# A rewritten attention stage: scores two batches ahead, a float32 transposed maximum, one bank for preparation, biases through the output

## The chip, the cores and the metric

One core of a Trainium2 chip runs the whole program. The metric is the device time of one execution in microseconds; of the kernel before, three timed runs and one profiled execution are given.

## What is computed

x and ctx are 32 x 128 x 128 in float32 (batches, positions, channels). The model is one gated cross-attention block and one gated mixture of experts:

```python
x = x + tanh(g_xattn) * xattn(layernorm(x), ctx, ctx)
x = x + tanh(g_ffn) * ffn(layernorm(x))

def xattn(q, k, v):                    # 16 heads of 8 channels
    q, k = rope(q), rope(k)
    Q, K, V = heads(q @ Wq.T + bq), heads(k @ Wk.T + bk), heads(v @ Wv.T + bv)
    attn = softmax(Q @ K.T / sqrt(8))
    return merge(attn @ V) @ Wo.T + bo

def ffn(x):                            # 8 experts, hidden 352, top 2
    xn = rms_norm(x) * scale
    ids, c = top2(xn @ w_router.T), softmax(...)
    return x + sum over the two experts of c * (val * silu(gate)) @ w_down
```

## The kernel before

The program is written engine by engine; each engine runs its own list in order, and semaphores join them. It has two stages. In the first, the batches go through attention and the router, and each row is scattered to a slot of its expert in DRAM. In the second, 72 tiles of 128 rows go through the experts, and results are scattered back and added.

Batches come in chunks of four (`CH`). A chunk is prepared at once, 512 columns wide: layer norm (`statistics`, `power` on GpSimd, `normalise` on ScalarE), transpositions of x and ctx, rotation (`rotate_q` on VectorE, `rotate_k` on GpSimd), projections (`project`, `project_v`). To keep float32's precision with bf16 products, q and k are split into three bf16 parts: `high` (ScalarE), `remainder` (VectorE), `middle` (ScalarE), `low` (GpSimd). SyncE stacks the parts by 12 DMAs into `qs` and `ks`, where a head's contraction has 62 rows.

For each batch b the scores are computed twice. `scores` gives them with queries on partitions, in four groups of four heads (g = 0 to 3, bank g % 2); `maximum` reduces each group on VectorE to the negated row maximum. That is transposed by TensorE (`transpose_maximum`), copied to `mTs` and written by two DMAs (`maxima`) as two more rows of `qs`. `scores_by_key` then gives the scores with keys on partitions and the maximum already subtracted, `exponent` takes the exponential from PSUM, and `weighted_values` multiplies with the values, which have a column of ones for the sum. `heads_out`, `heads_by_query`, `sums`, `divide`, `transpose_attended`, `attended`, `project_out` and `add_attention` bring the result back to rows and into `x_sb`.

The router's steps of a chunk follow one and two chunks later: `statistics2`, `power2`, `scales2`, `rows`, `transpose_rows`, `rows_transposed`, `router`, `take_scores`, the choice of experts (`choose_*`), `positions` (prefix sums on TensorE), `take_positions`, `place_*`, `scatter`.

Each engine's loop is written out by hand for eight batches (u = 0 to 7, j the loop's index, prv, nxt and second the neighbours) and runs as a hardware loop. In it `scores` are one batch ahead. The transposed maximum is split first (`split_maximum`: a bf16 cast and the bf16 rest, 16 numbers a partition each) and transposed as 32 columns of bf16. The PSUM banks are: scores 0 and 1, scores by key 2 and 3, weighted values and transposed heads both in 4, small results in 5, preparation of x, q, v and router rows in 6 (`PA`), of ctx and k in 7 (`PB`). Router scores and positions share bank 1 with the scores, so `scores` waits for `take_scores` and `take_positions` once a chunk.

Of the kernel before, what the change touches and what calls it, by code (L numbers as in the profile page):

```python
# [15 lines left out]
BF16 = mybir.dt.bfloat16  # L16
# [10 lines left out]
CH = 4  # L27
# [18 lines left out]
RW = 132  # L46
PAD_ROW = 2 * B * S
# [25 lines left out]
def later(j, u, k):  # L73

    return j + (u + k) // 8, (u + k) % 8


def inside(j, u):

    return not isinstance(j, int) or 0 <= 8 * j + u < B  # L80


def flamingo(nc, x, ctx_in, gates, consts, wqk, bqk, wv, bvb, wo, bob, nscale, wr, wup, wdn, tokrow, out):
    ctx = ExitStack()
    with ctx:
# [3 lines left out]
        def sem(name):  # L89
# [17 lines left out]
        wv_sb, bv_sb = sb("wv_sb", [128, 128]), sb("bv_sb", [128, 128])  # L107
        wo_sb, bo_sb = sb("wo_sb", [128, 128]), sb("bo_sb", [128, 128])
# [18 lines left out]
        nmx = sb("nmx", [128, NH])  # L127
        mh = sb("mh", [128, 2 * NH], BF16)
        nmx_halves = nmx[:, :].rearrange("p (h i) -> p h i", h=2)
        mh_parts = mh[:, :].rearrange("p (h part i) -> p h part i", h=2, part=NMAX)  # L130
        mTs = sb("mTs", [2 * NH, 2, S], BF16)
# [49 lines left out]
        NW1, NW2 = 5, 5  # L181

        w_in, w2_in, zeroed, cast = sem("w_in"), sem("w2_in"), sem("zeroed"), sem("cast")
        chunk_in = [sem("chunk_in0"), sem("chunk_in1")]
# [4 lines left out]
        pe_xT, pe_qk, pe_v, pe_nT, pe_r, pe_pos = map(sem, ("pe_xT", "pe_qk", "pe_v", "pe_nT", "pe_r", "pe_pos"))  # L189
        a_tg, a_xh, a_xT, a_hi, a_mid, a_exp, a_aT, a_xn, a_nT, a_e = map(  # L190
            sem, ("a_tg", "a_xh", "a_xT", "a_hi", "a_mid", "a_exp", "a_aT", "a_xn", "a_nT", "a_e"))
        d_max, d_mh, d_m, d_mT, d_rc, d_on, d_x1, d_q, d_r1, d_v = map(
            sem, ("d_max", "d_mh", "d_m", "d_mT", "d_rc", "d_on", "d_x1", "d_q", "d_r1", "d_v"))
# [6 lines left out]
        p_gbo, p_rs, p_k, p_lo, p_xb, p_rs2, p_rr = map(  # L200
            sem, ("p_gbo", "p_rs", "p_k", "p_lo", "p_xb", "p_rs2", "p_rr"))
# [19 lines left out]
        def blocks(eng, body):  # L221

            body(0)
            with eng.Fori(1, B // 8 - 1) as j:
                body(j)
            body(B // 8 - 1)
# [3 lines left out]

        @block.sync
        def _(sp):
            def load(j, cc):

                c = 2 * j + cc
                if counts(2 * c - 2):
# [1281 lines left out]
```

## Time and profile before

| what | us |
|---|---|
| median of three runs | 539.39 |
| lowest, highest | 538.32, 549.19 |
| the profiled execution | 541.74 |
| its span, first to last instruction | 539.7 |

The span is what the profile explains; 2.0 us of the profiled execution lie around it, and the execution was 2.35 us above the median. TensorE was granted 0.835 of its full clock on the mean over the span. Weight loads of TensorE (PEld) run beside its products (PE). "issue" in a chain or a wait is time for which the profile shows no releaser.

### The profile page before, as it was taken

Reading aid. Unit: us, or ns where it says so; the run is one execution under the profiler, and the core shown is the slowest. Engines: PE = TensorE matmul, PEld = TensorE weight load, DVE = VectorE, ACT = ScalarE, POOL = GpSimd, SP = SyncE. Lnnn points to the kernel's source line nnn. Section 1 sums busy time; section 2 is a strip of 40 time slices with the busy share of each in tenths; the row PEclk is TensorE's granted clock in tenths of the full one; section 3 lists DMA queues with packets and bytes.
Section 4 is the critical chain, followed back from the end, with each engine's and each line's share of the span. In section 5 each row is a group of like instructions: output and inputs, shape, how many; then the busy total and the mean of one; then the engine's idle time right before and its main releaser. Section 6 shows DMA issues by size and latency. Waiting matters only on the chain.

```text
span 539.7 us, 13510 instructions
## 1 busy us (share of the span) xinstructions
PE 426.2 (79%) x3718; PEld 284.0 (53%) x3719; DVE 314.5 (58%) x1157; ACT 257.6 (48%) x570; POOL 211.1 (39%) x205
## 2 busy tenths in 40 slices
PE   1648888888987979888799841599999999999910
PEld 1314545445455545454454530378787778778700
DVE  4346577586686685867666434155555555555525
ACT  2406547366374473664634521255555555555400
POOL 2651222265183361651705137134444434444410
PEclk9959699796698995978955655599999999999975
DMA  5225346441241321411400002222212111211049
GB/s 149 72 67 141 85 126 183 120 126 51 70 125 44 87 77 39 110 49 32 129 3 27 18 16 91 61 63 59 56 54 57 56 55 55 58 55 42 24 162 304
DMA packets 53307, 43.19 MB, mean 80 GB/s; under 512 B 7646, under 2 KB 49888, under 8 KB 53264
## 3 DMA queue, kind: packets, MB, share of 16 engines
q1 hardware_dynamic: 48272, 33.77, 22.7%
q0 software_dynamic: 4416, 8.63, 5.0%
q8 instruction: 20, 0.33, 0.3%
q10 hardware_dynamic: 576, 0.27, 0.2%
q14 instruction: 23, 0.19, 0.1%
HBM read 18.58 MB, written 11.75 MB: 56 GB/s over the span
## 4 chain that ended last, share of the span: by engine, by line
PE 46%; issue 23%; POOL 13%; DVE 6%; DMA 5%; ACT 3%; SPq 1%; POOLq 0%; DVEq 0%; ACTq 0%
PE bank L1432 9%; POOL slots_dram L435 9%; PE bank L1410 8%; PE bank L1412 8%; PE bank L1422 4%; PE bank L1197 3%; DMA yl<-result_dram 2%; PE bank L1198 2%; PE bank L1242 2%; PE bank L1402 2%; PE bank L1229 2%; POOL parts L408 1%; ACT pt L559 1%; POOL rs L391 1%; PE bank L1216 1%
## 5 line engine op out<-in xcount | busy, mean ns | idle before, releaser
L504 POOL DMA_INDIRECT result_dram<-ys,yi x72 | 70.3, 977 | 107.6 <-ACT ys L686 104.5
L559 ACT ACTIVATE pt<-bank 128x512 f32<-128x512 f32 x128 | 76.3, 598 | 52.9 <-PE bank L1229 51.9
L778 DVE TENSOR_REDUCE nmx<-bank 128x4 f32<-128x512 f32 x128 | 85.1, 678 | 11.9 <-PE bank L1216 7.1
L1128 DVE TENSOR_TENSOR hh<-sg,bank 128x352 f32<-128x352 f32 x72 | 37.5, 521 | 56.4 <-PE bank L1412 46.5
L435 POOL DMA_INDIRECT slots_dram<-xr,slu x64 | 62.2, 972 | 18.0 <-issue 17.7
L1432 PEld LDWEIGHTS bank<-wf_sb,hT 128*128 128x128 f32 (+1 forms) x432 | 56.8, 190 | 20.8 <-issue 16.7
L1432 PE MATMUL bank<-wf_sb,hT 128*128 (+1 forms) x432 | 60.7, 276 | 1.8 <-DVE hT L1138 1.8
L1242 PE MATMUL bank<-pt,v 128*9 128x128 f32 x1024 | 56.9, 309 | 4.5 <-ACT pt L559 3.4
L1216 PE MATMUL bank<-ks,qs 62*128 62x128 bf16 x512 | 45.3, 247 | 15.7 <-DMA ks<-parts 6.3
L1410 PE MATMUL bank<-wf_sb,xT 128*128 x144 | 56.3, 473 | 0.0
L686 ACT ACTIVATE ys<-bank,yc 128x128 f32<-128x128 f32 x72 | 26.4, 367 | 60.9 <-PE bank L1432 56.1
L1412 PE MATMUL bank<-wf_sb,xT 128*128 x144 | 55.1, 464 | 0.0
L408 POOL TENSOR_TENSOR parts<-r,parts 128x512 bf16<-128x512 f32 x16 | 18.6, 1168 | 84.9 <-ACT parts L552 84.9
L1229 PE MATMUL bank<-qs,ks 64*128 64x128 bf16 x512 | 44.7, 244 | 4.6 <-DMA qs<-mTs 4.6
L1216 PEld LDWEIGHTS bank<-ks,qs 62*128 62x128 bf16 x512 | 25.9, 105 | 34.6 <-issue 17.4
L1137 DVE COPY hT<-bank 128x256 f32<-128x256 f32 x72 | 30.6, 424 | 21.9 <-PE bank L1422 21.9
L1229 PEld LDWEIGHTS bank<-qs,ks 64*128 64x128 bf16 x512 | 27.2, 106 | 23.8 <-issue 15.7
L678 ACT ACTIVATE sg<-bank 128x352 f32<-128x352 f32 x72 | 33.4, 463 | 9.7 <-PE bank L1410 5.7
L670 ACT ACTIVATE xT<-bank,ns_sb 128x128 f32<-128x128 f32 x72 | 26.1, 362 | 21.9 <-PE bank L1402 21.1
L1412 PEld LDWEIGHTS bank<-wf_sb,xT 128*128 128x128 f32 x144 | 27.9, 194 | 15.8 <-issue 1.0
L1422 PE MATMUL bank<-con,hh 128*128 128x128 f32 (+1 forms) x216 | 35.5, 272 | 0.0
L545 ACT ACTIVATE parts<-bank,bqk_sb 128x512 bf16<-128x512 f32 x16 | 11.0, 687 | 50.5 <-PE bank L1198 50.5
(149 smaller groups left out, 728.0 us busy)
## 6 DMA issues: line engine op xcount, KB each, us to landing
qs<-parts SPq DMA_DIRECT2D x48, 128.0 KB
ks<-parts SPq DMA_DIRECT2D x48, 128.0 KB
xs<-slots_dram SPq DMA_DIRECT2D x72, 66.0 KB, 1.8
yl<-result_dram SPq DMA_DIRECT2D x8, 512.0 KB, 5.6
wf_sb<-in_wup SPq DMA_DIRECT2D x8, 352.0 KB, 3.3
x_sb<-in_x SPq DMA_DIRECT2D x8, 256.0 KB, 2.9
ctx_sb<-in_ctx_in SPq DMA_DIRECT2D x8, 256.0 KB, 3.4
out<-x_sb SPq DMA_DIRECT2D x8, 256.0 KB, 4.4
```

What stands on the lines that cost most here:

```text
L435: nc.gpsimd.indirect_dma_start(out=slots_dram, out_offset=bass.IndirectOffsetOnAxis(ap=slu[:, cc, k, kk:kk + 1], axis=0), in_=xr[:, cc, k, ...
L504: nc.gpsimd.indirect_dma_start(out=result_dram, out_offset=bass.IndirectOffsetOnAxis(ap=yi[:, r:r + 1], axis=0), in_=ys[:, r, :], in_offse ...
L559: nc.scalar.activation(pt[:, 4 * g:4 * g + 4, :], STB[g % 2][:, :].rearrange("p (h s) -> p h s", h=4), ACT.Exp, scale=SCORE_SCALE).then_in ...
L778: nc.vector.tensor_reduce(nmx[:, at:at + 4], SB[g % 2][:, :].rearrange("p (h s) -> p h s", h=4), AX.X, ALU.max, negate=True).then_inc(d_ma ...
L1128: nc.vector.tensor_tensor(hh[:, r % 2, :], sg[:, r % 2, :], bank[2 * (r % 2) + 1][:, 0:H], ALU.mult)\
L1216: last = mm(SB[g % 2][:, k * S:(k + 1) * S], qs[row:row + ROWS, cc, i, t0:t0 + S], ks[row:row + ROWS, cc, i, t0:t0 + S], start=True, stop= ...
L1229: last = mm(STB[g % 2][:, k * S:(k + 1) * S], ks[row:row + 64, cc, i, t0:t0 + S], qs[row:row + 64, cc, i, t0:t0 + S], start=True, stop=True)
L1242: last = mm(PVB[32 * k:32 * k + DK + 1, g * S:(g + 1) * S], v9[:, u // CH, u % CH, 4 * g + k, :], pt[:, 4 * g + k, :], start=True, stop=True)
L1410: mm(bank[2 * (r % 2)][:, 0:H], xT[:, r % 2, :], wf_sb[:, bass.ds(w + H, H)], start=True, stop=True)\
L1412: mm(bank[2 * (r % 2) + 1][:, 0:H], xT[:, r % 2, :], wf_sb[:, bass.ds(w, H)], start=True, stop=True)\
L1422: last = nc.tensor.transpose(bank[5][0:w, 128 * n:128 * n + 128], hh[:, r % 2, 128 * n:128 * n + w], ident)
L1432: last = mm(bank[6 + r % 2][:, 0:D], hT[0:wide, r % 2, 128 * n:128 * n + 128], wf_sb[0:wide, bass.ds(w + 2 * H + n * D, D)], start=(n == 0 ...
```

## The change

The first stage is written anew; the experts' stage keeps its code.

- The hardware loops of the first stage are gone: each engine's list is written for all 32 batches.
- `scores(b + 2)` are computed in batch b, `transpose_maximum(b + 1)` early in batch b; `nmx` has two buffers.
- The maximum is transposed in float32, as 16 columns, and split after it from PSUM (`maximum_high`, `maximum_low`), 16 partitions by 128. `mTs` is laid out so that the two DMAs each write one row in both halves of `qs`.
- Transposed heads get bank 6 (`HB`), which also takes router scores and positions. All preparation (x, ctx, q, k, v, router rows) goes through bank 7 (`PR`) in turn, spread over the four batches of a chunk, for chunk c + 2.
- The value bias and the output bias become one row, bv @ Wo + bo, computed once (`bop`) and added by a product with one row in `project_out`. `values` is now a ScalarE copy; GpSimd's `add_bias` is gone.
- The opening is new: constants and weights come over two queues, k's parts of chunk 0 are stacked from ScalarE's queue, the token table is loaded first, and `keep_warm` issues 24 and later 12 products of 512 columns that nothing reads.

```diff
-        SB, STB, PVB, SMALL, PA, PB = bank[0:2], bank[2:4], bank[4], bank[5], bank[6], bank[7]
-        heads_ps = PVB[:, :].rearrange("p (h d) -> p h d", h=NH)
-        mT_ps = SMALL[0:2 * NH, 256:320].bitcast(BF16)
+        SB, STB, PVB, SMALL, HB, PR = bank[0:2], bank[2:4], bank[4], bank[5], bank[6], bank[7]
+        heads_ps = HB[:, :].rearrange("p (h d) -> p h d", h=NH)
+        mT_ps = SMALL[0:NH, 256:384]
...
+            def maximum_high(b):
+                dve.wait_ge(pe_mT, b + 1)
+                if b >= 2:
+                    dve.wait_ge(m_in[b % 2], 32 * (b // 2))
+                nc.vector.tensor_copy(mTs[:, b % 2, 0, :], mT_ps).then_inc(d_mh, 1)
+            def maximum_low(b):
+                dve.wait_ge(d_mh, b + 1)
+                nc.vector.tensor_tensor(mTs[:, b % 2, 1, :], mT_ps, mTs[:, b % 2, 0, :], ALU.subtract).then_inc(d_mT, 1)
...
+            def project_k(n, ps):
+                pe.wait_ge(p_k, n + 1)
+                if n >= 2:
+                    pe.wait_ge(d_rq, n + 1)
+                if n >= 3:
+                    pe.wait_ge(a_nT, n - 2)
...
             def project_out(b):
                 pe.wait_ge(a_aT, b + 1)
-                mm(SMALL[:, D:2 * D], onT[:, :], wo_sb[:, :], start=True, stop=True).then_inc(pe_o, 1)
+                mm(SMALL[:, D:2 * D], ones[0:1, :], bop[:, :], start=True, stop=False)
+                mm(SMALL[:, D:2 * D], onT[:, :], wo_sb[:, :], start=False, stop=True).then_inc(pe_o, 1)
...
             def positions(c, b):
                 pe.wait_ge(d_mb, c + 1)
-                pe.wait_ge(d_max, min(4 * (b + 1), 4 * B) if isinstance(b, int) else 4 * (b + 1))
+                pe.wait_ge(d_on, min(b, B))
...
+            for b in range(B + CH + 1):                  # TensorE's list
+                c, u = b // CH, b % CH
+                if real(b):
+                    scores_by_key(b, 0)
+                    scores_by_key(b, 1)
+                if real(b + 2):
+                    scores(b + 2, 0)
+                if real(b + 1):
+                    transpose_maximum(b + 1)
+                if real(b - 1):
+                    heads_by_query(b - 1)
...
```

Each engine's new list follows the same batches. In a chunk, preparation on TensorE stands so: `project_v(c + 1)` and `positions(c - 2)` in the first batch (u = 0), both transpositions of c + 2 in the second, `project_q(c + 2)` and `transpose_rows(c - 1)` in the third, `project_k(c + 2)` and `router(c - 1)` in the fourth.

The order on TensorE in a batch that prepares nothing. Names: L1216 and L1229 of before, L1123 and L1136 of after are `scores` (banks 0, 1) and `scores_by_key` (banks 2, 3); L1242 and L1149 `weighted_values`; L1251 and L1166 `heads_by_query`; L1259 and L1173 `transpose_maximum`. Before, second batch of a chunk, from its last weighted values of the batch ahead:

```order
L1242 MATMUL bank4<-pt,v9 9x128 x8
L1216 MATMUL bank1<-ks,qs 128x128 x4
L1251 MATMUL bank4<-con,oT 128x128 x4
L1216 MATMUL bank0<-ks,qs 128x128 x4
L1216 MATMUL bank1<-ks,qs 128x128 x4
L1229 MATMUL bank2<-qs,ks 128x128 x4
L1229 MATMUL bank3<-qs,ks 128x128 x4
L1265 MATMUL bank5<-con,on 128x128
```

After, the start of the second batch of a chunk on the same engine:

```order
L1136 MATMUL bank2<-qs,ks 128x128 x4
L1136 MATMUL bank3<-qs,ks 128x128 x4
L1123 MATMUL bank0<-ks,qs 128x128 x4
L1173 MATMUL bank5<-con,nmx 16x128
L1166 MATMUL bank6<-con,oT 128x128 x4
L1123 MATMUL bank1<-ks,qs 128x128 x4
L1149 MATMUL bank4<-pt,v9 9x128 x4
L1136 MATMUL bank2<-qs,ks 128x128 x4
L1077 MATMUL bank7<-con,xh 128x128 x4
```

The scores by key now come first, the heads' transposition goes to bank 6 instead of the bank of the weighted values, and the maximum's transposition stands ahead of it instead of near the end of the batch.

On TensorE in the fourth batch of a chunk, around `project_k` (L1103, L1104; it stood as L1197, L1198 in a chunk's first batch) after the change:

```order
L1149 MATMUL bank4<-pt,v9 9x128 x4
L1136 MATMUL bank2<-qs,ks 128x128 x4
L1103 MATMUL bank7<-ka,wqk_sb 128x512
L1104 MATMUL bank7<-kb,wqk_sb 128x512
L1149 MATMUL bank4<-pt,v9 9x128 x4
L1136 MATMUL bank3<-qs,ks 128x128 x4
L1123 MATMUL bank0<-ks,qs 128x128 x4
L1178 MATMUL bank5<-con,on 128x128
```

What moved: the projection stood behind `transpose_maximum`, ahead of two groups of weighted values; now it stands between the first and the second group, ahead of the scores by key of the fourth.

## Rows read from the trace of the kernel before

**Rows 1.** Busy time of each engine by stage of the program; columns in the head row.

```profile
...
41.20:305.36 264.16, 226.94 (x2545) 134.34 (x2538) 182.83 (x652) 145.69 (x290) 103.45 (x93) 0.81 0.30 83
...
341.12:539.70 198.58, 169.83 (x1008) 133.47 (x1008) 102.15 (x376) 95.29 (x248) 70.33 (x72) 0.93 0.26 78
```

**Rows 2.** The same view, four batches of one chunk, cut at scores_by_key(b, 0).

```profile
...
215.16:222.74 7.58, 7.24 (x90) 4.29 (x86) 6.48 (x23) 4.24 (x8) 3.02 (x3) 1.00 0.32 83
222.74:229.15 6.41, 4.73 (x80) 2.57 (x73) 6.02 (x21) 5.16 (x11) 5.31 (x6) 1.00 0.46 132
229.15:236.60 7.45, 6.66 (x82) 4.45 (x84) 4.96 (x25) 5.38 (x12) 4.49 (x5) 0.93 0.32 90
236.60:250.48 13.88, 11.40 (x104) 6.76 (x103) 8.08 (x28) 5.08 (x11) 3.75 (x3) 0.67 0.00 1
```

**Rows 3.** Timeline, one maximum: copy, SP issue of its two DMAs, first product using it.

```profile
...
226.40 0.20 DVE L798 COPY mTs<-bank 32x128 bf16<-32x128 bf16 x1
...
226.63 1.36 SPq L281 DMA_DIRECT2D qs<-mTs  x2
...
229.15 0.41 PE L1229 MATMUL bank<-qs,ks 64*128 64x128 bf16 x8 [0.57 <-DMA qs<-mTs]
```

**Rows 4.** Chain of waits through the longest batch: start, us, what.

```profile
...
242.94 1.02 DVE mh L790
...
245.19 0.68 DVE qb L747
...
246.63 2.00 PE bank L1197 x2
```

**Rows 5.** Groups by line and shape, 180 to 250 us; mean ns stands after "busy".

```profile
...
L778 DVE TENSOR_REDUCE nmx<-bank 128x4 f32<-128x512 f32 x31 | 20.6, 676 | 0.1
L559 ACT ACTIVATE pt<-bank 128x512 f32<-128x512 f32 x31 | 18.5, 599 | 10.5 <-PE bank L1229 10.3
...
L567 ACT ACTIVATE oT<-bank 128x512 f32<-128x512 f32 x8 | 4.8, 597 | 7.2 <-PE bank L1242 7.2
...
L790 DVE TENSOR_TENSOR mh<-nmx,mh 128x16 bf16<-128x16 f32 x8 | 3.0, 375 | 0.0
...
L574 ACT ACTIVATE onT<-bank 128x128 f32<-128x128 f32 x7 | 1.9, 275 | 3.2 <-PE bank L1265 2.8 <-issue 0.4
...
L811 DVE TENSOR_TENSOR on<-bank,rc 128x128 f32<-128x128 f32 x7 | 1.9, 279 | 0.0
...
L804 DVE RECIPROCAL rc<-bank 128x16 f32<-128x16 f32 x7 | 1.8, 255 | 6.1 <-PE bank L1251 6.1
...
L798 DVE COPY mTs<-bank 32x128 bf16<-32x128 bf16 x8 | 1.6, 203 | 1.1 <-PE bank L1259 1.1
L787 DVE CAST mh<-nmx 128x16 bf16<-128x16 f32 x8 | 1.5, 183 | 0.1
...
L766 DVE TENSOR_TENSOR v<-bank,bv_sb 128x512 f32<-128x512 f32 x2 | 1.4, 684 | 0.0
```

**Rows 6.** Timeline, steps of preparation on TensorE inside one chunk.

```profile
...
218.18 1.13 PE L1197 MATMUL bank<-ka,wqk_sb 128*128 128x512 f32 x2
...
219.14 1.02 PE L1198 MATMUL bank<-kb,wqk_sb 128*128 128x512 f32 x2
...
220.97 1.16 PE L1204 MATMUL bank<-wv_sb,cTs 128*128 128x128 f32 x8
...
232.72 1.06 PE L1287 MATMUL bank<-wr_sb,nTs 128*128 128x8 f32 x8
```

**Rows 7.** Timeline, opening: first scores and first maxima.

```profile
...
30.50 0.62 PE L1216 MATMUL bank<-ks,qs 62*128 62x128 bf16 x8 [4.07 <-DMA ks<-parts]
...
33.29 2.68 DVE L778 TENSOR_REDUCE nmx<-bank 128x4 f32<-128x512 f32 x4 [4.26 <-DMA tok_sb<-in_tokrow]
```

**Rows 8.** Timeline, closing: last batch's variance and last slot numbers.

```profile
...
317.48 1.67 POOL L422 TENSOR_TENSOR rs<-ve,mhalf 128x8 f32<-128x8 f32 x1 [17.94 <-DVE ve L840]
...
328.05 0.17 DVE L932 CAST slu<-slf 128x8 uint32<-128x8 f32 x1
```

More of the change, by code:

```diff
@@ L46 @@
 RW = 132
+NCA = 3 * 128
+WARM1, WARM2 = 24, 12
 PAD_ROW = 2 * B * S
@@ new lines, in stack_k_low, with maxima @@
+            def stack_k_low(n):
+                sp.wait_ge(a_mk, n + 1)
+                stack(n, 1, (1, 4))
+                sp.wait_ge(p_lk, n + 1)
+                stack(n, 1, (2,))
+            def maxima(b):
+                sp.wait_ge(d_mT, b + 1)
+                t0 = (b % CH) * S
+                for part in range(NMAX):
+                    row = ROWS + part
+                    sp.dma_start(qs[row:128:64, b // CH % 2, :, t0:t0 + S], mTs[:, b % 2, part, :])\
+                        .then_inc(m_in[b % 2], 16)
@@ L499, in send @@
+            scatter(NCH - 3, (2, 3))
+            power2(NCH - 1)
+            scatter(NCH - 2, range(CH))
+            scatter(NCH - 1, range(CH))
             def send(q):
@@ L586, in rows_transposed @@
-            def rows_transposed(j, cc):
-                c = 2 * j + cc
+                act.wait_ge(scattered[c % 2], 16 + 128 * (c // 2))
+                for k in batches:
+                    last = nc.scalar.activation(xr[:, c % 2, k, :, 0:D], x_sb[:, CH * c + k:CH * c + k + 1, :].to_broadcast([128, 2, D]),
+                                                ACT.Identity, bias=nb2[:, k:k + 1], scale=rs2[:, c % 2, 1, k:k + 1])
+                if CH - 1 in batches or c == NCH - 1:
+                    last.then_inc(a_xn, 1)
@@ L957, in _ @@
             nc.vector.memset(PVB[:, :], 0.0).then_inc(d_zero, 1)
+            shift(0)
+            statistics(1)
+            variance(1)
+            widen(1)
+            dve.wait_ge(c_in, 16 * NW0)
+            rotate_q(0)
+            remainder(0, 0, STB[0])
+            remainder(0, 1, STB[1])
+            shift(1)
             dve.wait_ge(w_in, 16 * NW1)
@@ L1077, in _ @@
-            choose_values(J, 1)
-            choose_experts(J, 1)
-            choose_masks(J, 1)
-            choose_sum(J, 1)
-            probabilities(J, 1, 0)
-            take_positions(J, 1)
-            probabilities(J, 1, 1)
-            place_rows(J, 1)
-            probabilities(J, 1, 2)
-            place(J, 1)
-            place_numbers(J, 1)
+                maximum(0, g)
+            maximum_high(0)
+            maximum_low(0)
+            shift(2)
+            for g in range(4):
+                maximum(1, g)
@@ L1369, in _ @@
-            blocks(pe, body)
-            J = B // 8 - 1
-            weighted_values(J, 7, 3)
-            positions(J, 0, B)
-            heads_by_query(J, 7)
-            transpose_attended(J, 7)
-            project_out(J, 7)
-            transpose_rows(J, 1)
-            router(J, 1, B)
-            positions(J, 1, B)
+                scores(0, g)
+            pe.wait_ge(d_bo, 1)
+            transpose_maximum(0)
+            for g in range(4):
+                scores(1, g)
+            pe.wait_ge(d_rq, 1)
```

1134 lines of the change are left out of this document (507 added, 627 removed).

## The prediction

> **What bounds the kernel now.** I read the stages first. From the first `scores_by_key` at 41.20 us to that of the last batch at 305.36 us lie 31 batches in 264.16 us [rows 1], 8.52 us each. The router and the experts behind them take 234.3 us more and keep their code. So the question is the pitch of a batch. Over that stage TensorE shows 226.9 us busy (its ends are modelled), VectorE 182.8, ScalarE 145.7, GpSimd 103.5, and the granted clock is 0.81: no engine is full, though VectorE at 5.9 us a batch is the highest that can be trusted. The reader should see this as a ring of waits, not as a full engine.
>
> Cutting one chunk at its four batches shows the ring [rows 2]: 7.58, 6.41, 7.45 and 13.88 us. The lightest, 6.41 us, ends on a DMA: the transposed maximum is copied at 226.40, SyncE issues its two transfers at 226.63, and the product that reads them starts at 229.15, 2.5 us after the issue [rows 3]. One batch of lookahead is too little: the last maximum, its split, transposition, copy and transfer all stand between two batches. The longest, 13.88 us, is another thing. There the preparation of a coming chunk meets the router's steps: the chain [rows 4] goes over a subtraction of 16 numbers that took 1.02 us, over the rotation of q (its second half 0.68) that stands on VectorE ahead of `take_positions`, and over a projection at half speed, 2.00 us for its first half where the other projection took 1.13 at 218.18 [rows 6]. The granted clock in this batch is 0.67; in the two that went fast it is 1.00 [rows 2].
>
> **The change part by part.**
>
> *A light batch (no preparation).* I walk it from the end of the last exponential of batch b-1, with hops of about 0.05 us. TensorE runs the last weighted values and the two score products, done at about 0.75, then the first of `scores(b+2)`, done at 0.95. VectorE: maximum 0.68, two copies of the transposed maximum of b+1 at 0.20 each, maximum 0.68, reciprocal 0.26, a gap of 0.1, division 0.28 [rows 5]: 0.95 + 2.40 = 3.35. Then the transposition of the attended batch (0.4), ScalarE's copy 0.28, and the last exponential 0.60 [rows 5]: 4.65, 4.8 with the hops. ScalarE's own load is less: four exponentials, the heads' copy and the attended copy, 4 x 0.60 + 0.60 + 0.28 = 3.3 [rows 5]. The maximum's transfer now fits: the copies end at 2.1, plus 0.2 and 2.5 [rows 3] is 4.8, just when the next batch asks for it. TensorE loses one of its concurrent pairs (scores 1 and scores 3 now stand alone) and gets a one-row product for the bias in each batch: 0 to 0.4 us. I take **5.2 us** (ends 4.7 and 5.7), against 6.41 for the lightest now.
>
> *Preparation, in a chunk of four batches.* It now stands inside the batches and TensorE runs in order, so I count all of it as path, at full speed. A projection is 218.18 to 220.16, 2.0 us, twice; values 1.2; router 1.1 [rows 6]. Three sets of four transpositions at 0.6 and the positions at 0.5 have no row of their own; the value products above them bound them (0 to 1.2 each). Sum 2 x 2.0 + 1.2 + 1.1 + 1.8 + 0.5 = 8.6 us. The one bank for preparation (bank 7) adds a wait: `project_k` stands behind ScalarE's copy of the router's rows, which comes after the heads' copy and two exponentials, so about 1.0 us once a chunk (0 to 2). A full chunk: 4 x 5.2 + 8.6 + 1.0 = 30.4 us, against 35.32 now [rows 2].
>
> *VectorE as the floor.* Its busy time in the chunk now is 6.48 + 6.02 + 4.96 + 8.08 = 25.54 us [rows 2]. Removed: the values with their bias, 0.684, which ScalarE takes; the cast and the subtraction, 4 x (0.183 + 0.375) [rows 5]. Added: a second copy, 4 x 0.203. That leaves 23.4 us, 5.9 a batch, below 30.4: it does not bound unless waits cut it up. The added copies read 16 partitions of PSUM and might take 0.17 to 0.375 each; the row of the copy is the nearest.
>
> The subtraction stands at a mean of 375 ns, and at 1.02 us where GpSimd was at its rotation [rows 4, 5]. Both its inputs are in SBUF; the new one reads PSUM and SBUF. The Trainium skill ("SBUF — State Buffer", Who interferes with whom) says that a VectorE instruction contends with a GpSimd instruction that reads SBUF only if two of its inputs are there, and then waits for the whole of it. The trace agrees for the old form. By that rule the new subtraction stays near 0.2 us; against it, at 0.375, VectorE would have 4 x 0.17 = 0.7 us a chunk more, which would still be hidden.
>
> GpSimd drops its bias addition, and SyncE's order per chunk stays: three stacks, maxima, six stacks, maxima, three stacks, with the loads in the third batch. What is queued behind SyncE's wait for a maximum is the stack of the next chunk; the last three of it go out in the chunk's second batch and are asked for in the third, two batches early. I cost this at nothing, since the next products come some 2.5 us after that issue; if it is late, it is 0 to 2 us a chunk. The unrolled loops drop register work between instructions: 0, a gain if anything.
>
> *Half speed.* All this is at full speed. The mean clock of the stage is 0.81, and half speed came where TensorE waited. The new order spreads preparation over four batches, so I charge 1 us a chunk (0 to 3): 31.4 us.
>
> *The stage.* Chunk 0 has no router work (its 1.1 + 0.6 + 0.5 and the wait of 1.0): 28.2. Chunks 1 to 5: 5 x 31.4 = 157.0. Chunk 6 has no q or k any more: 20.8 + 1.2 + 2.2 + 0.5 = 24.7. Three batches of chunk 7: 15.6 + 2.2 = 17.8. Together 227.7, a gain of 264.2 - 227.7 = **36.5 us**.
>
> *Opening.* The first scores waited for their stacks until 30.50, the first maxima for the token table until 33.29 [rows 7], the loop began at 41.20. The table now comes first, k's stacks go out on ScalarE's queue, and warm-up products raise the clock; but both projections of chunk 1, all scores of batch 1 and 12 warm-up products now stand ahead of the loop. First scores at about 30, maxima 3 us, transposition and transfer 3.5, rest of the warm-up 2: about 38. A gain of **3 us** (-2 to 8).
>
> *Closing.* From 317.48 to 328.05 the variance of the last batch becomes slot numbers [rows 8]. The order of these steps is kept, but choosing experts of chunk 6 moves from batch 31 behind it, onto this path: some eight small VectorE steps of 0.2, and the probabilities come after the last slot numbers. A loss of **2.5 us** (0 to 5). The experts keep their 198.6 us [rows 1].
>
> *Sum.* 541.74 - 36.5 - 3 + 2.5 = 504.7 us for the profiled execution (span 539.7 and 2.0 around it). It stands 2.35 above the median of the runs, so I predict **502 us**.
>
> **The rivals.**
>
> *A. The lookahead does more.* If a light batch takes 4.7 us and nothing runs at half speed, the stage loses 31 x 0.5 + 6 = 21.5 us more: 481 us. For it: ScalarE's 3.3 and VectorE's 5.9. Against: VectorE already has 5.9 a batch as a mean, so the heavy batches can't follow. 0.18.
>
> *B. In-order waits eat a part.* In a chunk's first batch `positions` waits for VectorE's `choose_sum`, behind four maxima and the choice, and the last weighted values of the batch, with ScalarE's next heads' copy, stand behind it: 2 us. Late stacks add 1. Over 5.5 chunks, 16.5 us: 519 us. For it: VectorE's 8.08 us in the one batch where such steps meet now [rows 2]. 0.22.
>
> *C. The ring only changes its name.* The maximum's transfer, or the exchange of one VectorE step for another, keeps the pitch at 8.5 us: only opening and closing move, 539 us. For it: 4.8 us for the transfer is as late as the batch. 0.09.
>
> *D. Slower: the one bank serialises.* Its seven uses a chunk (two transpositions, q, k, v, the router's rows, and again the next) each wait until ScalarE has copied (0.6 to 0.7) and VectorE taken the remainder (0.7), with TensorE's queue stopped behind. At 1.5 us each that is 10.5 us a chunk; over six chunks 63 us, at half speed in the thin stretches: 565 us. It decides once such waits exceed 6 us a chunk. Against: the uses are spread, at most two to a batch, with exponentials between. 0.06.
>
> **How the numbers follow.** The forecast has 0.45, A 0.18, B 0.22, C 0.09, D 0.06. The bounds of the unknown terms (light batch 4.7 to 5.7, half speed 0 to 3) put the forecast's own range at 485 to 518; 482 to 520 takes in most of A and all of B and leaves 2 in 10 out. About 2% is what a measurement of this kernel can tell from no change, 10.8 us. Faster by more than that: 0.45 + 0.18 + 0.22 = 0.85; within: 0.09; slower: 0.06.
>
> **What would show it.** In the changed profile: starts of the first `scores_by_key` of neighbouring batches 5 to 6 us apart in chunk 7 and 7 to 8 in chunks 1 to 5; the first of them near 38 us; its wait for the maximum's DMA short; the subtraction at 0.2 us; mean clock above 0.81. It is wrong if TensorE waits for long ahead of `positions`, `project_k` or the first scores of a chunk, if VectorE idles ahead of its maxima for over 1 us a batch, or if the expert stage moves.

## The result and the profile after

The changed kernel takes 534.25 us (median of 10 runs, 524.77 to 539.69); the kernel before, beside it, 539.69 us (10 runs, 538.32 to 549.19). The ratio is 0.976, 95% interval 0.967 to 0.985: faster, clear of noise, but a gain of 2% is not shown. The quotient of the two medians is 0.990, a gain of 5.4 us or 1%. I had predicted 502 us, in a range of 482 to 520. The profiled execution took 522.12 us (span 520.0, mean clock 0.878), 12.1 us less than the median. Its span is 19.7 us shorter than that of the kernel before. It is the fastest of the changed kernel's twelve executions on record, whose spans have a mean of 531.3 us, so what follows shows the change at its best. Ratios leave out runs more than 1.5% above the fastest of their kernel, which keeps a quarter of the changed kernel's and nearly all of the other's, so that a ratio can lie below the quotient of the medians, and for four kernels below, where too few runs were left, the medians stand alone.

First the stages. These are the attention stage, from the first `scores_by_key` to that of the last batch, and the experts, to be read beside the rows of before [rows 1]. The experts' row of before begins 1.76 us ahead of their first product (342.88), the one here with it, so the experts took 196.8 and 196.5 us from there. Columns: stretch and its length, busy time of TensorE, weight loads, VectorE, ScalarE and GpSimd, granted clock, DMA share, GB/s.

```profile
...
44.73:285.45 240.72, 226.16 (x2582) 134.22 (x2582) 168.13 (x595) 142.34 (x292) 94.01 (x81) 0.89 0.31 85
...
323.47:520.00 196.53, 169.66 (x1008) 133.34 (x1008) 102.09 (x376) 95.49 (x248) 70.40 (x72) 0.93 0.26 78
```

The stage went from 264.16 to 240.72 us: 23.4 less, where I expected 36.5. It is thin on VectorE (168.1 of 240.7) and full on TensorE (226.2). The same view, cut at the four batches of chunk 4, answers to [rows 2]; then come two batches of chunk 7.

```profile
...
171.73:179.32 7.59, 6.72 (x100) 4.44 (x97) 6.94 (x28) 5.79 (x13) 6.59 (x7) 1.00 0.44 118
179.32:185.47 6.15, 6.15 (x86) 3.86 (x83) 5.66 (x28) 3.77 (x9) 3.68 (x4) 1.00 0.43 122
185.47:194.83 9.36, 7.68 (x87) 4.14 (x83) 6.95 (x21) 5.83 (x12) 5.49 (x4) 1.00 0.08 26
194.83:205.57 10.74, 10.74 (x91) 5.68 (x87) 4.51 (x16) 4.61 (x9) 0.57 (x1) 0.68 0.12 29
```

```profile
...
274.85:280.16 5.31, 5.20 (x79) 3.06 (x75) 4.94 (x24) 2.94 (x6) 1.67 (x1) 1.00 0.02 5
280.16:285.45 5.29, 4.93 (x66) 2.81 (x63) 2.44 (x12) 4.68 (x10) 3.20 (x4) 1.00 0.10 30
```

A light batch takes 5.3 us, as predicted (5.2). In a full chunk the first batch stayed where it was (7.58, now 7.59), the third got longer (7.45, now 9.36), and the fourth, 10.74 us (13.88 before), shows TensorE busy all through at a mean clock of 0.68. What stands between the third and the fourth is in the timeline of chunk 4: start, length, engine, line, operation, and in brackets the idle time before it. First TensorE, then VectorE.

```profile
...
192.29 0.49 PE L1183 MATMUL bank<-wo_sb,onT 128*128 128x128 f32 x2
193.93 0.63 PE L1193 MATMUL bank<-con,xr 128*128 128x128 f32 x4 [1.15 <-issue]
194.49 0.41 PE L1149 MATMUL bank<-pt,v 128*9 128x128 f32 x8
...
195.61 1.12 PE L1166 MATMUL bank<-con,oT 128*128 128x128 f32 x4
...
198.28 2.07 PE L1103 MATMUL bank<-ka,wqk_sb 128*128 128x512 f32 x2
200.14 1.91 PE L1104 MATMUL bank<-kb,wqk_sb 128*128 128x512 f32 x2
```

```profile
...
192.49 0.68 DVE L734 TENSOR_REDUCE nmx<-bank 128x4 f32<-128x512 f32 x1
193.09 0.74 DVE L726 SCALAR_TENSOR_TENSOR r<-bank,bqk_sb,parts 128x512 f32<-128x512 f32 x1
193.74 0.34 DVE L762 SCALAR_TENSOR_TENSOR x_sb<-bank,tg,x_sb 128x128 f32<-128x128 f32 x1
...
202.84 0.69 DVE L734 TENSOR_REDUCE nmx<-bank 128x4 f32<-128x512 f32 x1 [4.28 <-PE bank L1123]
```

`transpose_rows` (L1193) writes the one bank for preparation, which VectorE's `remainder` of q (L726) still reads: 193.09 + 0.74 = 193.83, and TensorE starts at 193.93 after 1.15 us of nothing. The view gives "issue" as the releaser, since the wait is one of four in a row; VectorE's record tells which. The remainder itself stood behind the fourth maximum of its batch. The same 1.15 us are at 92.25, 126.04 and 160.07. Just behind, the clock falls to half: L1103 takes 2.07 us, where the same step took 1.13 at full speed [rows 6], and VectorE idles 4.28 us for the scores behind it.

A second stop is in chunk 6. SyncE first, then TensorE:

```profile
...
249.04 1.14 SPq L271 DMA_DIRECT2D qs<-mTs  x2
250.23 2.63 SPq L238 DMA_DIRECT2D ks<-parts  x3
```

```profile
...
254.84 0.39 PE L1123 MATMUL bank<-ks,qs 62*128 62x128 bf16 x4 [2.04 <-DMA ks<-parts]
```

The last three transfers of k's stack are queued behind the maximum's two. They are issued until 252.86, and the first scores of the next chunk wait 2.04 us for them (0.72 and 0.53 us at 152.56 and 186.41). A third stop, 0.87 us ahead of `positions`, stands in the first batch of chunks 3 to 5.

The opening, on TensorE:

```profile
...
33.57 0.41 PE L1123 MATMUL bank<-ks,qs 62*128 62x128 bf16 x8
...
39.49 5.30 PE L1070 MATMUL bank<-warm 128*128 128x512 bf16 x12
44.73 0.55 PE L1136 MATMUL bank<-qs,ks 64*128 64x128 bf16 x8
```

The first scores came 3.1 us later than before [rows 7], and the 12 warm-up products take 5.30 us, at half speed (the granted clock is 0.50 from 39.49 to 44.79), ahead of the loop: it starts at 44.73 instead of 41.20. The closing (GpSimd's power, then VectorE's last slot numbers):

```profile
...
297.72 1.67 POOL L399 TENSOR_TENSOR rs<-ve,mhalf 128x8 f32<-128x8 f32 x1 [6.51 <-DVE ve L780]
...
308.13 0.35 DVE L857 CAST slu<-slf 128x8 uint32<-128x8 f32 x1
```

That is 10.41 us between the starts, against 10.57 before [rows 8]. From the last batch's start to the first product of the experts it is 323.47 - 285.45 = 38.0 us, against 342.88 - 305.36 = 37.5.

### The profile page after: what moved, and what is told of

Same layout as the page of the kernel before. It is cut to its first block, busy times and chain, and to the rows that moved or that the text cites. A ratio compares the mean times of both kernels' runs of the same rounds, so it can differ in the third digit from the quotient of the medians.

```text
span 520.0 us, 13155 instructions
## 1 busy us (share of the span) xinstructions
PE 438.5 (84%) x3820; PEld 289.9 (56%) x3821; DVE 306.2 (59%) x1119; ACT 257.7 (50%) x578; POOL 205.4 (40%) x196
## 4 chain that ended last, share of the span: by engine, by line
PE 67%; DVE 11%; DMA 7%; issue 5%; SPq 4%; POOL 3%; ACT 2%; ACTq 1%; POOLq 0%; DVEq 0%
PE bank L1347 10%; PE bank L1325 9%; PE bank L1327 8%; PE bank L1149 5%; PE bank L1337 5%; PE bank L1123 4%; PE bank L1136 4%; DVE nmx L734 3%; DMA ks<-parts 3%; PE bank L1166 3%; POOL slots_dram L411 3%; DMA yl<-result_dram 2%; PE bank L1103 2%; SPq L238 2%; PE bank L1183 2%
## 5 line engine op out<-in xcount | busy, mean ns | idle before, releaser
L734 DVE TENSOR_REDUCE nmx<-bank 128x4 f32<-128x512 f32 x128 | 86.2, 681 | 60.6 <-PE bank L1123 60.1
L524 ACT ACTIVATE pt<-bank 128x512 f32<-128x512 f32 x128 | 72.6, 596 | 25.8 <-PE bank L1136 25.7
L1021 DVE TENSOR_TENSOR hh<-sg,bank 128x352 f32<-128x352 f32 x72 | 37.5, 521 | 56.7 <-PE bank L1327 46.4
L1347 PEld LDWEIGHTS bank<-wf_sb,hT 128*128 128x128 f32 (+1 forms) x432 | 56.8, 190 | 20.9 <-issue 16.8
L1123 PE MATMUL bank<-ks,qs 62*128 62x128 bf16 x512 | 53.8, 232 | 6.1 <-DMA ks<-parts 4.0
L1149 PE MATMUL bank<-pt,v 128*9 128x128 f32 x1024 | 55.1, 290 | 0.3 <-ACT pt L524 0.2
L1123 PEld LDWEIGHTS bank<-ks,qs 62*128 62x128 bf16 x512 | 32.0, 100 | 18.8 <-issue 5.4
L1136 PE MATMUL bank<-qs,ks 64*128 64x128 bf16 x512 | 41.3, 232 | 0.0
L1136 PEld LDWEIGHTS bank<-qs,ks 64*128 64x128 bf16 x512 | 23.4, 99 | 24.0 <-issue 22.3
L531 ACT ACTIVATE oT<-bank 128x512 f32<-128x512 f32 x32 | 19.0, 595 | 26.3 <-PE bank L1149 26.0
## 6 DMA issues: line engine op xcount, KB each, us to landing
yl<-result_dram SPq DMA_DIRECT2D x8, 512.0 KB, 5.6
```

What stands on the lines that cost most here:

```text
L524: nc.scalar.activation(pt[:, 4 * g:4 * g + 4, :], STB[g % 2][:, :].rearrange("p (h s) -> p h s", h=4), ACT.Exp, scale=SCORE_SCALE).then_in ...
L734: nc.vector.tensor_reduce(nmx[:, b % 2, at:at + 4], SB[g % 2][:, :].rearrange("p (h s) -> p h s", h=4), AX.X, ALU.max, negate=True).then_i ...
L1021: nc.vector.tensor_tensor(hh[:, r % 2, :], sg[:, r % 2, :], bank[2 * (r % 2) + 1][:, 0:H], ALU.mult)\
L1123: last = mm(SB[g % 2][:, k * S:(k + 1) * S], qs[row:row + ROWS, c % 2, i, t0:t0 + S], ks[row:row + ROWS, c % 2, i, t0:t0 + S], start=True, ...
L1136: last = mm(STB[g % 2][:, k * S:(k + 1) * S], ks[row:row + 64, c % 2, i, t0:t0 + S], qs[row:row + 64, c % 2, i, t0:t0 + S], start=True, st ...
L1149: last = mm(PVB[32 * k:32 * k + DK + 1, g * S:(g + 1) * S], v9[:, c % 2, b % CH, 4 * g + k, :], pt[:, 4 * g + k, :], start=True, stop=True)
```

## The experiments

Thirteen kernels ran. The changed kernel did not run beside them, the kernel before did, and its medians there were 537.1 to 540.2 us; so differences from 534.25 are between sessions. The number of runs counts the profiled one. Each chunk below is counted from first exponential to first exponential, and its time at half speed is read from the record of the granted clock.

**The warm-up alone.** `-WARM1, WARM2 = 24, 12` `+WARM1, WARM2 = 24, 0`

> The changed kernel without the 12 products of 512 columns that stand ahead of its loop (WARM2 = 0). In its profile they took 5.30 us, 39.49 to 44.79, at half speed, and the first scores_by_key started at 44.73. If they only delay the loop: first scores_by_key at 40 to 41, chunk 0 still about 26.6 us, and the time 4 us lower. Rival: they pay for themselves by raising the clock for chunk 0; then chunk 0 takes 29 us or more (it took 26.6 with no half speed) and the time is the same within 2 us.

Measured: 525.38 us (517.71 to 529.62, 4 runs), ratio to the kernel before 0.978 (0.972 to 0.984). The loop began 2.7 us earlier, and chunk 0 took 28.4 us (4.9 at half speed) instead of 26.6. So the 12 products cost 2.7 and return 1.8 us; the first scores don't come earlier without them. By median the kernel is 8.9 us faster, where I expected 4; the profile accounts for 0.9 of it in the opening and chunk 0. The mean time at half speed over all executions is 145 us, against 162 in the changed kernel. Why, no run shows. One thing against a simple rule: in chunk 6 TensorE waits 1.22 us for k's stack (253.46), and no fall follows.

**The order of the fourth batch.** In `u == 3`, `project_k` moves from ahead of `weighted_values(b, 1)` to behind `project_out(b - 1)`.

> project_k moved on TensorE from ahead of the second group of weighted values to behind project_out in a chunk's fourth batch; nothing else. Theory that the order costs: at 198.28 to 202.05 the projection held back the scores by key of group 3, and VectorE idled 4.3 us ahead of its third maximum; with the projection behind, it overlaps the maxima and the last exponentials: the fourth batch falls from 10.7 to 8 to 9 us in chunks 2 to 4, 10 us less in all. Rival, that the half speed sets it: the fourth batch stays over 10 us wherever the projection stands, because all of TensorE's work in it is slow, and the time changes by under 3 us.

Measured: 540.67 us (532.85 to 542.33, 10 runs), ratio 0.994 (0.989 to 1.000): not 10 us less, but 6.4 more than the changed kernel by median. At full speed the fourth batch takes 7.7 us so and 7.9 in the order of the change. So the order's own share is 0.2 us, and the fourth batches of 12.0 and 12.6 us that this kernel still has are those with 10 and 11 us at half speed. The theory fell.

**Products that nobody reads, to keep TensorE busy.** Four into the bank for preparation ahead of `transpose_rows`, behind its wait for the remainder, and, in another kernel, four into the heads' bank:

```
+                if u == 2 and there(c - 1) and c < NCH:
+                    keep_warm(HB, 4)
                 if u == 2 and there(c - 1):
                     transpose_rows(c - 1)
```

> Four products of 512 columns that nothing reads, in the place where TensorE waits 1.15 us for the router's rows in a chunk's third batch (ahead of transpose_rows, chunks 0 to 6), into the preparation bank. They take up to 0.85 us of the wait. If this wait is what lets the speed fall to half in the batches behind it (6.8 us at half in chunks 2 to 4, each beginning just behind that wait), the mean granted clock rises from 0.878 of the profiled run to 0.90 or more and the time falls by 5 to 10 us. If not, the clock stays and the time grows by 0 to 4 us.

> Four products of 512 columns that nothing reads into the heads' bank, which is free there, in the same 1.15 us wait, with no wait of their own (in the fill tried before, they stood behind the wait for the remainder, so the wait stayed 1.33 us and they came on top). The wait for the remainder stays as long; only TensorE is busy in it. If the clock follows TensorE's work: no fall behind the third batch in chunks 2 to 5, fourth batch 7.9 us, time 6 to 12 us lower. If the clock falls for another reason: falls stay, time unchanged.

Measured: 530.27 us (526.73 to 533.77, 4 runs; 0.982, 0.977 to 0.987) and 529.41 us (521.77 to 534.48, 4 runs). In the profiled run of the first the falls behind the third batch are gone in chunks 1, 3 and 5 (fourth batch 7.9 us), in that of the second in chunks 1 to 5; but half speed came elsewhere, 20.5 us of it in chunk 4 of the first, 8 to 10 us in the second batches of chunks 3 to 5 of the second. These three falls begin 2.4, 2.0 and 1.6 us behind the end of the stop of 0.87 us ahead of `positions` (139.84, 174.37, 208.89). So with one stop filled, half speed came behind another. The gain is 4 to 5 us.

**One batch ahead instead of two.** `scores(b + 2, g)` and `maximum(b + 2, g)` become `(b + 1, g)`, `transpose_maximum(b + 1)` goes behind `project_out`, and VectorE's two steps on it behind `add_attention`.

> The changed kernel with the lookahead taken back: scores one batch ahead, and the maximum's transposition behind project_out, its two copies behind add_attention, as before; the own bank for heads, the float32 transposition, the biases and the preparation stay. Theory that the lookahead is the gain: light batches of chunk 7 go from 5.3 to 6.4 us or more (6.4 was the lightest before) and the whole to 540 to 560. Rival, that the gain came from the banks and the spread preparation: light batches under 5.8 and the whole within 5 us of the changed kernel.

Measured: 671.38 us (670.52 to 672.25, 4 runs), ratio 1.246 (1.242 to 1.250), mean clock 0.72, and every batch from the second on at 11.4 to 14.1 us: far more than the 540 to 560 of the theory. The second batch of lookahead is what carries this order of TensorE: without it each batch stops for its maximum, up to 2.6 us for the transfer alone, and 297 of the 394 us from the first to the last exponential are at half speed. How much of the 137 us is wait and how much clock is not separated.

**The maximum split from SBUF, as before, with the new lookahead.** `split` (a cast and a subtraction) stands behind the fourth maximum on VectorE, ahead of `remainder` and `add_attention`, and the transposition is in bfloat16.

> One part undone: the maximum is again split on VectorE from SBUF (16 numbers a partition, twice) and transposed as 32 columns of bf16 with one copy behind it, the two-batch lookahead and the rest stay. VectorE gets two instructions of 0.17 us (up to 1.0 where GpSimd is at its rotation) and loses the subtraction from PSUM of 0.28. Theory that the float32 form is worth little beside the lookahead: within 3 us of the changed kernel. Rival, that the blocked subtraction was a cost: 4 to 8 us slower, with single subtractions of 1 us on the chain.

Measured: 564.55 us (564.38 to 567.68, 4 runs), ratio 1.052 (1.042 to 1.061): much more than either theory gave. VectorE and TensorE in its chunk 2:

```profile
...
133.98 0.17 DVE L742 CAST mh<-nmx 128x16 bf16<-128x16 f32 x1
134.19 0.18 DVE L744 TENSOR_TENSOR mh<-nmx,mh 128x16 bf16<-128x16 f32 x1
134.28 0.75 DVE L728 SCALAR_TENSOR_TENSOR r<-bank,bqk_sb,parts 128x512 f32<-128x512 f32 x1
```

```profile
...
135.13 1.08 PE L1199 MATMUL bank<-con,xr 128*128 128x128 f32 x4 [1.64 <-issue]
136.14 0.62 PE L1155 MATMUL bank<-pt,v 128*9 128x128 f32 x8
```

The two small steps push the remainder back by half a microsecond, and TensorE's stop ahead of `transpose_rows` grows from 1.15 to 1.64 us in each of four chunks. That is 2 us. With it goes a mean clock of 0.80, and the fourth batches of chunks 1 to 3 take 11.3 to 11.5 us. Other stops changed too: in chunk 0 the one ahead of `transpose_maximum` is 1.06 us instead of 0.56, with a fall right behind it, and one ahead of `positions` is 1.36 instead of 0.87. So the 30 us are those of all that the form of the maximum moves, and no single stop's.

**q's remainder earlier.** On VectorE, in the third batch:

```
+                if u == 2 and there(c + 2):
+                    remainder(c + 2, 0, PR)
                 if u == 2 and there(c + 3):
                     statistics(c + 3)
                 if real(b + 2):
                     maximum(b + 2, 3)
-                if u == 2 and there(c + 2):
-                    remainder(c + 2, 0, PR)
```

> VectorE's remainder of q (it reads the one preparation bank) moved ahead of the next chunk's statistics and the fourth maximum in a chunk's third batch; nothing else. In the changed kernel TensorE waits there 1.15 us ahead of transpose_rows until that remainder has ended (193.83 to 193.93). Theory that this wait, of the one bank, is what lets the clock fall behind it: TensorE waits 0 to 0.3 us, the falls behind the third batch of chunks 2 to 5 vanish, the fourth batch falls from 10.7 to 7.9 us, and the time is 8 to 12 us lower. Rival, that only the wait itself goes: 1 us a chunk, 6 us in all at most, and the falls stay.

Measured: 524.73 us (518.94 to 526.81, 4 runs), ratio 0.977 (0.968 to 0.986). By median that is 9.5 us less than the changed kernel, inside the theory's 8 to 12. The stop of 1.15 us and the fall behind it are gone: chunks 1 and 2 take 28.5 and 28.6 us, where they had 31.0 and 35.4, and the third batches 7.8 instead of 8.9 to 9.4. Then the stop for k's stack (2.32 us at 235.69) opens one long stretch at half speed. Over all executions the mean time at half speed is 156 us, against 162: most of what went behind the third batches came back elsewhere. Two windows of this run, in one view:

```profile
...
45.00:234.00 189.00, 183.98 (x2196) 110.82 (x2193) 146.87 (x514) 123.16 (x254) 81.75 (x68) 0.95 0.39 104
234.00:284.00 50.00, 48.15 (x422) 27.77 (x422) 22.58 (x83) 21.65 (x46) 17.14 (x17) 0.50 0.08 26
```

**Three edits together**: no second warm-up, the remainder early, and three products that nobody reads in the heads' bank ahead of `positions`.

> No warm-up ahead of the loop, the remainder of q early, and three products of 512 columns into the heads' bank ahead of positions, where TensorE waits 0.87 us for choose_sum in a chunk's first batch. If the parts add: 4 us of the opening and 8 to 12 us of the falls, so 510 to 518 us with a mean clock of 0.89 or more. If the falls move elsewhere when one wait is closed, as with the fill in the preparation bank: 522 to 530 us.

Measured: 509.02 us (503.40 to 513.34, 4 runs), ratio 0.943 (0.932 to 0.953). In its profile the wait for k's stack is the only long stop left in the loop behind chunk 0, and 30.7 us at half speed begin with it:

```profile
...
236.92 0.60 PE L1123 MATMUL bank<-ks,qs 62*128 62x128 bf16 x4 [2.02 <-DMA ks<-parts]
```

**k's stack ahead of the maximum.** On SyncE:

```
+                if u == 1 and there(c + 1):
+                    stack_k_low(c + 1)
                 if real(b + 1):
                     maxima(b + 1)
                 ...
-                if u == 1 and there(c + 1):
-                    stack_k_low(c + 1)
```

> One line moved on SyncE: in a chunk's second batch the last three transfers of k's stack go out ahead of the maximum's two, not behind them. In the changed kernel the first scores of the next chunk waited for that stack 0.72, 0.53 and 2.04 us (chunks 3, 4, 6 of the profiled run). Theory 1, the wait ends on the queue's order: the three waits go, the fall to half speed in chunk 6 goes with its 2.04 us, and the maximum's transfer comes 0.5 us later at no cost: chunk 6 at about 25 instead of 28.2 us, 4 to 6 us in all, about 529. Rival: the transfers are slow by themselves and land no earlier (same as the changed kernel, 534); or the maximum's delay shows ahead of the second pair of products of the batch, 0.5 us in each of seven chunks (3 us slower).

> The same move on SyncE, on top of the three edits together (no second warm-up, q's remainder ahead of the third maximum on VectorE, three products that nobody reads ahead of the positions). There the 2.02 us wait for k's stack in chunk 6 (at 236.92 us) was followed by 30.7 us at half speed, through chunk 7's first batch: chunks 6 and 7 took 33.5 and 24.0 us where at full speed they take about 26 and 20. Theory 1, that wait starts the fall: 8 to 11 us less, about 499 us. Rival: TensorE falls to half speed there anyway, with the pitch of chunk 6: 508 us as without the move.

> The kernel with the move on SyncE and without the three products that nobody reads; no second warm-up and q's remainder early stay. Theory 1, what slows the stage are the waits and these are gone by now, so that the products do nothing: equal within 3 us of the one with them. Rival: the products keep the clock up behind the wait for the positions (0.87 us in a chunk's first batch), and without them a fall of 3 to 7 us at half speed comes back in some chunks: 6 to 10 us slower.

Measured: alone on the changed kernel 521.50 us (511.29 to 524.25, 4 runs); on top of the three edits **502.97 us** (492.59 to 503.16, 4 runs); the same without the three idle products 503.77 us (498.73 to 512.96, 4 runs). The kernel before took 538.29 beside them. The waits for k's stack are gone in the profiles of the first two, all but one of 0.57 us in the third, and chunk 6's third batch takes 5.7 us in all three, where it had 9.9 in the changed kernel. Alone the move gave more by median than I expected (13 us, not 5), but its profiled execution has a span of 522.4 us, 2.4 more than the changed kernel's: chunk 6 went from 28.2 to 24.1, and more half speed came in chunks 1, 3 and 7. The maximum's delay shows once in the loop of the first, as 0.27 us, and not in the other two. Between the last two kernels there is no difference I can claim: with the stops gone, the idle products do nothing I can measure. Chunk 3 of the last one, four batches:

```profile
...
127.61:135.21 7.60, 6.73 (x101) 4.45 (x97) 6.93 (x28) 5.80 (x13) 6.61 (x7) 1.00 0.43 115
135.21:141.36 6.15, 6.15 (x87) 3.86 (x83) 5.68 (x29) 3.77 (x9) 3.70 (x4) 1.00 0.90 247
141.36:149.48 8.12, 7.55 (x87) 4.14 (x83) 6.12 (x19) 5.82 (x12) 5.48 (x4) 1.00 0.91 254
149.48:157.35 7.87, 7.81 (x91) 4.62 (x87) 5.15 (x19) 4.61 (x9) 0.58 (x1) 1.00 0.54 130
```

That is 29.7 us for a full chunk at full speed, where I had 30.4, and it still has the 0.57 us in its third batch and 0.87 in its first.

**The two moves alone, and four warm-up products.** The remainder early and k's stack early, with 12 products in the second warm-up as in the change, and with 4:

> The changed kernel with two edits only: on VectorE q's remainder stands ahead of the third batch's maximum, on SyncE the last three transfers of k's stack stand ahead of the maximum's two. The second warm-up's 12 products stay. Theory 1, TensorE's two stops in a chunk's third batch (1.15 us for the one bank for preparation, 0.5 to 2 us for k's stack) and the half speed that follows are what my sum lacked: all of the stage's missing 13 us, so 510 us, between the changed kernel (534) and that without the second warm-up (504). Rival: the two edits give only their own waits back, 6 x (1.15 + 0.5) + 1.5 = 11 us, 523 us.

> The same two edits with 4 products in the second warm-up in place of 12. Theory 1, at half speed each of the products takes 0.44 us of the path (12 took 5.30 us), and they buy back at most 1.8 us of chunk 0: 4 products cost 1.8 us and keep little, so within 2 us of the kernel with none (504). Rival: 4 of them are enough to lift the clock for chunk 0's first batch: 2 us faster than with none.

Measured: 515.01 us (507.36 to 518.73, 6 runs), ratio 0.946 (0.937 to 0.954), and 511.11 us (504.64 to 517.08, 6 runs), ratio 0.935 (0.929 to 0.942). The stage in the profiled runs of the kernel with 12, and of the one with none (503.77 us), a fence each:

```profile
...
44.45:275.07 230.62, 225.78 (x2582) 135.08 (x2582) 168.20 (x595) 141.96 (x292) 94.31 (x81) 0.88 0.33 90
```

```profile
...
41.84:261.62 219.78, 214.07 (x2582) 129.32 (x2582) 168.84 (x598) 141.79 (x293) 95.57 (x82) 0.95 0.35 95
```

The two moves took 19.2 us from the median (534.25 to 515.01), between my theory (24) and the rival (11). In the profiles they took 10.1 us from the stage (240.72 to 230.62), and the stops that went add up to 7.9 of it. The clock there did not rise, 0.89 and 0.88: from the first to the last exponential 54.6 us are at half speed, where the changed kernel had 51.2. The falls behind the two stops are gone and others have come, here in chunks 4 and 5 and in chunk 7:

```profile
...
165.78:182.84 17.06, 17.06 (x138) 10.06 (x136) 9.83 (x38) 7.88 (x16) 9.32 (x8) 0.50 0.22 60
203.33:213.57 10.24, 10.24 (x84) 6.15 (x83) 6.87 (x26) 4.58 (x10) 4.22 (x4) 0.50 0.21 58
251.12:271.60 20.48, 20.48 (x196) 11.77 (x196) 12.96 (x60) 8.45 (x18) 2.96 (x3) 0.50 0.02 5
```

The first two begin 0.2 and 1.8 us behind stops of 0.87 us ahead of `positions` (165.57, 201.56). Ahead of the third TensorE shows no stop over 0.15 us since 201.56. Over all executions the picture is better than in the one: the mean time at half speed goes from 162 to 136 us and the mean span from 531.3 to 512.0, so that at a third of a microsecond each (see the end) about 9 of the 19 us are the clock. That is an estimate.

The kernel with none has the clock of 0.95 and another 10.8 us less of stage. It differs from this one by the 12 warm-up products alone, so this is not the moves' doing, and its profiled execution is the fastest of its four. By median taking them out came with 11 us here and 9 on the changed kernel, more than the 5.30 us that they take, and the mean time at half speed went from 136 to 117 us here. What links them to the clock later in the program stays open. Four warm-up products did not lie within 2 us of none by median (511.1 against 503.8); their ranges overlap, and the two kernels were not run side by side, so that is open. They took 1.89 us.

## Why the prediction was wrong

**What was right.** The light batch (5.2, measured 5.3). The lookahead: no scores by key wait for the maximum's transfer in chunks 1 to 7 of the profiled run, where one batch less costs 137 us. VectorE as no bound: 168.1 us busy in 240.7. The full-speed sum of chunks 1 to 5, as shown below. The new subtraction, by its second input in PSUM: I took 0.2 us a copy with bounds 0.17 to 0.375, and the cast takes 0.27 and the subtraction 0.28. Both are hidden. The Trainium skill ("SBUF — State Buffer", Who interferes with whom) speaks of a lock between GpSimd and a VectorE instruction that reads two operands from SBUF. The trace agrees: all 32 of the new subtraction lie at 278 to 279 ns, while the old one ran from 156 to 1141.

**The sum, term by term, in the profiled execution.** I had 504.7 us there and it took 522.12, so 17.4 are missing. The stage lacks 13.0 (240.7 against 227.7), the opening 6.5 (+3.5 where I had -3), and the closing gives 2.0 back (+0.5 where I had +2.5). Inside the stage, against 28.2, 157.0, 24.7 and 17.8: chunk 0 took 26.6 us, chunks 1 to 5 169.1, chunk 6 28.2, and three batches of chunk 7 16.8.

**The step that failed: "so I charge 1 us a chunk (0 to 3)" for half speed.** A full chunk that stayed at full speed would be 30.9 us in the changed kernel, its waits included: 7.6 + 6.3 + 9.1 + 7.9, batches without half speed, the third from the kernel with `project_k` late, the others from its own profile. In chunks 1 and 2 the first batch is shorter (6.5 in its own profile, 6.7 in that same kernel's chunk 2), which makes 29.8 and 30.0. The five chunks together are 152.5 us so, where I had 5 x 30.4 = 152.0. They took 169.1, which leaves 16.6 us, 3.3 a chunk where I had charged 1; 44 us of them were at half speed. I had read that half speed comes where TensorE waits, and then argued that preparation spread over four batches ends it. It did not: stops of 0.5 to 1.15 us stayed in the first and the third batch of a chunk, and the clock fell behind the longest of them and elsewhere.

**The stops, of which I had one in the wrong place and one at nothing.** I put the one bank's wait at `project_k`, 1.0 us; it came at `transpose_rows`, 1.15, because q's remainder stands behind two maxima on VectorE. I costed SyncE's order of stacks and maxima at nothing, 0 to 2: it took 0.5 to 0.7, and 2.04 in chunk 6, whose batches are shorter, so that, as I take it, the transfer has less time. The move alone brings chunk 6 from 28.2 to 24.1 us, below my 24.7: 2.04 of it the stop, the rest the clock. Rival B's wait for `positions` came as described, at 0.87 instead of 2 us. Of my own signs of being wrong, long waits ahead of `positions` and of a chunk's first scores, both are there. Of the rivals B, 519 us, was nearest in kind, but it priced the stops and not the clock behind them. C, 539 us, is nearest to the median by number only: its pitch of 8.5 us a batch did not stay, it is 7.8 over the stage and 5.3 in a light batch.

**The opening.** I had the first scores at 30 and they came at 33.57, since both projections of chunk 1 stand ahead of them; and I took 2 us for the rest of the warm-up, which is 5.3.

**From the profile to the median.** I subtracted 2.35 us, as in the kernel before. Here the profiled execution was 12.1 us below the median, so 14.5 us more of the miss of 32 are this: a second term that failed. The spread goes with the clock: the spans of the changed kernel go from 520.0 us at a mean clock of 0.878 to 541.1 at 0.827.

**What is shown and what is not.** That the two moves save 19 us of 534 is measured, and that their waits go is in the profiles. That half speed is what the sum of chunks 1 to 5 lacked is shown by the batches without it. What makes the clock fall is shown only in part. For the stops: in the changed kernel a fall begins 0.6 to 1.9 us behind the end of each of the five long ones (92.25, 126.04, 160.07, 193.93, 254.84), and the falls behind a chunk's third batch end when the stop there is taken away. Against them as the whole cause: nothing falls behind the stops of 0.87 us at 144.50 and 178.55, nor behind the 1.22 us without the second warm-up; with both long stops gone the profiled execution has as much half speed as before, in other places, once 20.5 us of it with TensorE shown busy throughout. Why the clock falls in some chunks' first batches and in chunk 7 with no stop over 0.6 us ahead of it stays open, and so does what the warm-up products do to it. Moving `positions`, or giving q and k a bank of their own, was not tried.

The best kernels are the two at 503 and 504 us, 6 to 7% below the kernel before.

## What to carry to other kernels

When an engine is filled in order at full speed, look first for its short stops and name for each the record that ends it. A stop of 1.15 us behind a step that stood one place too late in another engine's queue was followed by a batch 2.9 us too long (10.74 for 7.88), and one of 2.04 us behind two transfers in SyncE's by 2.1 us more: at least as much again by the slow clock as by the wait. Moving the step that TensorE waits for ahead of one that it does not yet need gave 19 us here; filling the stops with idle products gave 4 to 5. Don't expect the slow clock to go with them: some of it came back elsewhere. And when a kernel's time swings with the clock, predict the median with that swing, not from one profiled execution.

## What the runs showed of the hardware

**The spread goes with the clock, mostly at a third.** Time at half speed is 2 x (1 - mean clock) x span. For the changed kernel that is 127 us at a span of 520.0 and 187 us at 541.1: 21.1 us of span for 60 of half speed, 0.35 each. The kernel with `project_k` late gives 0.32 (531.0 at 0.851, 540.5 at 0.826), that with the two moves 0.34 (505.5 at 0.888, 516.9 at 0.858), that with none of the second warm-up and both moves 0.36 (496.9 at 0.899, 511.1 at 0.863). Other kernels with four executions each lie between 0.27 (one batch ahead) and 0.60 (idle products in the heads' bank). The Trainium skill ("TensorE: Matmul & The Clock Gate", HAM oscillation — how this bites in real kernels) charges half of the throttled time as penalty. The kernels with the most executions here show a third; that a part of TensorE's time is waits or overlap that the clock does not stretch would explain it, but no run separates that.

**The two kernels at one clock.** At 0.832 the changed kernel took a span of 537.8 us, and the kernel before 539.7 at 0.835 in its profiled execution. Between clocks of 0.840 and 0.847 seven executions of the changed kernel have a mean span of 532.8 us and ten of the kernel before 535.8. So at one clock the change is worth 2 to 3 us of span, and the rest of the 19.7 between the profiled executions is less time at half speed (the stage's clock went from 0.81 [rows 1] to 0.89); I had expected it as shorter waits.

**Small changes of stops came with large ones of the clock.** Half a microsecond more ahead of `transpose_rows` in the kernel with the split, 2 us in all beside smaller changes elsewhere, came with 30 us. Its mean half-speed time is 229 us, that of the changed kernel 162: by an estimate at 0.34 each, 23 us of the 30 are the clock.

**Half speed can last while TensorE is busy.** From 251.12 to 271.60 in the kernel with the two moves TensorE shows 20.48 us busy in 20.48 (its ends are modelled) and the granted clock is 0.50; a light batch takes 8.3 us there and 5.3 at full speed.
